# Seam between attention and the last feed-forward stage: its first chunk prepared inside attention's last step

### What is the reference?

```python
def _layernorm(x, axis=-1, eps=1e-05):
    m = jnp.mean(x, axis=axis, keepdims=True)
    v = jnp.var(x, axis=axis, keepdims=True)
    return (x - m) / jnp.sqrt(v + eps)

# attention: 16 heads of 64, each block of 128 queries sees its own and the previous block
    scores = jnp.einsum('bhnqd,bhnkd->bhnqk', qb, kcat) * scale
    attn = jax.nn.softmax(scores, axis=-1)
    ctx = jnp.einsum('bhnqk,bhnkd->bhnqd', attn, vcat)
    return merged @ Wo.T + bo

# feed-forward
    x_prev = jnp.concatenate([jnp.zeros((B, 1, C), x.dtype), x[:, :-1, :]], axis=1)
    xr = mu_r * x + (1.0 - mu_r) * x_prev
    xk = mu_k * x + (1.0 - mu_k) * x_prev
    r = jax.nn.sigmoid(jnp.einsum('btc,dc->btd', xr, W_r))
    k = jnp.einsum('btc,dc->btd', xk, W_k)
    k_act = jnp.square(jax.nn.relu(k))
    out = r * jnp.einsum('btc,dc->btd', k_act, W_v)

# the whole
    x = x + _L0_attn_a_ref(_layernorm(x, axis=-1), L0_attn_a_W, L0_attn_a_b)
    x = x + _L0_ffn_ref(_layernorm(x, axis=-1), ...)
    x = x + _L0_attn_b_ref(_layernorm(x, axis=-1), ...)
    x = x + _L0_ffn_ref(_layernorm(x, axis=-1), ...)
```

### What was edited?

The load of the last stage's first chunk moves in SyncE's list from behind step 62's third probability transpose to ahead of it. On VectorE its moments move to the head of attention's last step, its shift between step 63's third low half and first context, its key mixes ahead of the third context and its receptance mixes ahead of the fourth; one residual (block 59) moves behind the two low halves. On TensorE its transposes move from behind the last value product to between the second one and an output projection. On ScalarE the last context's high half moves from ahead of the copies behind to behind the chunk's two high halves. On TensorE the chunk's receptance moves from behind the last four output projections to ahead of them. No work is added or taken away.

```diff
@@ -459,11 +459,14 @@
             if side is not None:
                 side.vector(dve, c)
 
+        def first_mixed(m):
+            for k in ((1, 0), (0, 1))[m == R]:
+                mixed(0, m, k)
+
         def opening(residual):
-            for m, k in sorted(MIX_NTH, key=MIX_NTH.get):
-                mixed(0, m, k)
             low_of(0, K)
             low_of(0, R)
+            residual(past.STEPS - 5)
             moments(1)
             shift_of(1)
             moments(2)
@@ -473,7 +476,7 @@
                 mixed(1, m, k)
             shift_of(2)
 
-        return step, moments, shift_of, opening
+        return step, moments, shift_of, lambda: first_mixed(K), lambda: first_mixed(R), opening
 
     def scalar(act_e):
         need = Need(act_e)
@@ -604,16 +607,16 @@
         def early(context_high):
             normalize(0, 0)
             normalize(0, 1)
-            context_high()
             edge(0)
             behind_of(0, R, 1)
             behind_of(0, K, 1)
             behind_of(0, R, 0)
             behind_of(0, K, 0)
-
-        def opening():
             high_of(0, K)
             high_of(0, R)
+            context_high()
+
+        def opening():
             normalize(1, 0)
             normalize(1, 1)
             relu_of(0, 0)
@@ -726,14 +729,14 @@
         def opening(output):
             keys_of(0, 0)
             keys_of(0, 1)
+            receptance(0, 1)
+            receptance(0, 0)
             output(past.STEPS - 4)
             output(past.STEPS - 3)
             transposes(1, 1)
             transposes(1, 0)
             output(past.STEPS - 2)
             output(past.STEPS - 1)
-            receptance(0, 1)
-            receptance(0, 0)
 
         return step, opening
 
@@ -1139,7 +1142,7 @@
             sp.dma_start(bv_cols[:, :], bv).then_inc(const_in, 16)
             sp.dma_start(out_bias[:, :], bo.partition_broadcast(P)).then_inc(const_in, 16)
 
-        def at_step(t):
+        def at_step(t, ahead_of_third=None):
             S, g = divmod(t, NG)
             turn_p(t - 1, 3)
             if t == -4:
@@ -1147,6 +1150,8 @@
             turn_context(t - 2)
             turn_p(t, 0)
             turn_p(t, 1)
+            if ahead_of_third is not None:
+                ahead_of_third()
             turn_p(t, 2)
             if t + 6 >= SB:
                 turn_x(t + 6)
@@ -1428,8 +1433,9 @@
             key_product(t + 2, 2)
             p_low_of(t, 3)
 
-        def last_step(next_moments, next_shift):
+        def last_step(next_moments, next_shift, next_keys_mixed, next_receptance_mixed):
             t = STEPS - 1
+            next_moments(0)
             tops(t, 0)
             tops(t, 1)
             context(t - 1, 1)
@@ -1440,15 +1446,15 @@
             tops(t, 3)
             context(t - 1, 3)
             p_low_of(t, 2)
+            next_shift(0)
             context(t, 0)
             p_low_of(t, 3)
             context(t, 1)
             residual(t - 5)
-            next_moments(0)
+            next_keys_mixed()
             context(t, 2)
-            next_shift(0)
+            next_receptance_mixed()
             context(t, 3)
-            residual(t - 4)
 
         return first_moments, first_shift, first_low, wide_bias, output_bias, at_step, last_step, residual
 
@@ -1753,7 +1759,7 @@
             keys_of(t + 2, 0)
             values_product(t, 1)
 
-        def last_step():
+        def last_step(next_transposes):
             t = STEPS - 1
             scores(t, 1)
             values_product(t - 1, 2)
@@ -1761,6 +1767,7 @@
             values_product(t, 0)
             output(t - 5)
             values_product(t, 1)
+            next_transposes()
             output(t - 4)
             values_product(t, 2)
             values_product(t, 3)
@@ -1810,9 +1817,9 @@
                 at(t)
             for c in range(15, END):
                 f1(c)
-            for t in range(-3, LAST - 7):
+            for t in range(-3, LAST - 8):
                 at(t)
-            f2(-4)
+            at(LAST - 8, lambda: f2(-4))
             for t in range(LAST - 7, LAST - 5):
                 at(t)
             for c in range(-3, -1):
@@ -1855,10 +1862,10 @@
 
         @block.vector
         def _(dve):
-            f1, _, _, _ = ffn1.vector(dve)
+            f1, _, _, _, _, _ = ffn1.vector(dve)
             (first_moments, first_shift, first_low, wide_bias, output_bias, at, last_step,
              residual) = attn.vector(dve)
-            f2, moments, shift_of, f2_opening = ffn2.vector(dve)
+            f2, moments, shift_of, keys_mixed, receptance_mixed, f2_opening = ffn2.vector(dve)
             for c in range(-4, 14):
                 f1(c)
             first_moments()
@@ -1874,7 +1881,7 @@
             output_bias()
             for t in range(0, LAST - 7):
                 at(t)
-            last_step(moments, shift_of)
+            last_step(moments, shift_of, keys_mixed, receptance_mixed)
             f2_opening(residual)
             residual(attn.STEPS - 2)
             residual(attn.STEPS - 1)
@@ -1908,8 +1915,7 @@
             bias_product()
             for t in range(-8, LAST - 7):
                 at(t)
-            last_step()
-            f2(-1)
+            last_step(lambda: f2(-1))
             f2_opening(output)
             for c in range(1, END):
                 f2(c)
```

### What did one profiled run look like?

The page is one execution under the profiler, slowest core; times in us unless marked ns, Lnnn a source line. Parts: engine busy times, 40 slices in busy tenths (PEclk is TensorE's granted clock), DMA queues, the critical chain, the costliest instruction groups (busy, mean ns, idle before and its releaser), DMA issues. The chain is left out here.

```text
span 1602.3 us, 46976 instructions
## 1 busy us (share of the span) xinstructions
PE 1492.1 (93%) x16866; PEld 1142.8 (71%) x16866; DVE 1402.0 (88%) x3859; ACT 1324.3 (83%) x2442; POOL 1141.7 (71%) x911
## 2 busy tenths in 40 slices
PE   5999978899999999999999999999999999779998
PEld 4888745577777677766767777767776777668887
DVE  5999668999999999999999999999998999857885
ACT  5999768888888888888888888888888888749996
POOL 4665367778787887878787878787888777623443
PEclk8999989999999999999999999999999999979999
DMA  5232338899999999999999999999999998962331
GB/s 213 93 123 92 103 68 141 163 175 175 182 176 173 172 171 172 176 180 177 171 174 169 169 183 178 173 178 176 168 166 172 173 164 163 173 148 83 107 108 67
DMA packets 729886, 247.94 MB, mean 155 GB/s; under 512 B 689588, under 2 KB 716472, under 8 KB 729656
## 3 DMA queue, kind: packets, MB, share of 16 engines
q1 hardware_dynamic: 711816, 228.93, 75.8%
q10 hardware_dynamic: 17840, 16.00, 3.7%
HBM read 47.73 MB, written 25.17 MB: 45 GB/s over the span
## 5 line engine op out<-in xcount | busy, mean ns | idle before, releaser
L1302 DVE CUSTOM_DVE_ANT_0 at_prob<-banks,at_masks,pre_s_scale 128x256 f32<-128x256 f32 (+1 forms) x1024 | 421.2, 472 | 27.8 <-PE banks L1733 10.9
L1465 ACT ACTIVATE at_prob<-at_prob,at_top 128x256 f32<-128x256 f32 (+1 forms) x1024 | 428.3, 490 | 15.9 <-DVE at_top L1302 13.4
L1314 DVE TENSOR_TENSOR at_halves<-at_prob,at_halves 128x1024 f16<-128x1024 f32 (+1 forms) x256 | 330.7, 1292 | 3.1 <-ACT at_halves L1474 3.1
L1618 PE MATMUL banks<-at_xt,pre_w_h 128*128 128x512 f16 x1024 | 297.1, 382 | 12.1 <-ACT at_v_l L1493 9.1
L1733 PE MATMUL banks<-at_kt,at_qt 32*128 32x256 f32 (+1 forms) x4096 | 251.1, 381 | 40.9 <-POOL at_qt L1204 20.1
L1733 PEld LDWEIGHTS banks<-at_kt,at_qt 32*128 32x128 f32 x4096 | 197.0, 185 | 102.1 <-issue 97.6
L1474 ACT ACTIVATE at_halves<-at_prob 128x1024 f16<-128x1024 f32 (+1 forms) x256 | 263.3, 1029 | 6.1
L1194 POOL TENSOR_TENSOR at_kt<-at_k_by 128x512 f32<-128x512 f32 x128 | 173.8, 1358 | 65.4 <-DVE at_halves L1314 62.1
L1184 POOL TENSOR_TENSOR at_q_by<-at_q_first,at_tables 128x512 f32<-128x512 f32 x128 | 175.5, 1376 | 61.8 <-DVE at_halves L1314 59.6
L1689 PE MATMUL banks<-at_v_h,at_pt 128*128 128x65 f16 x1984 | 208.0, 195 | 10.1 <-DMA at_pt<-at_halves 7.0
L1689 PEld LDWEIGHTS banks<-at_v_h,at_pt 128*128 128x128 f16 x1984 | 182.0, 98 | 44.7 <-issue 23.0
(11 more groups left out here) (123 smaller groups left out, 3317.5 us busy)
## 6 DMA issues: line engine op xcount, KB each, us to landing
f_x<-in_x SPq DMA_DIRECT2D x16, 512.0 KB, 3.7
x_after_ffn<-f_x SPq DMA_DIRECT2D x16, 512.0 KB, 2.7
f_x<-x_after_attention SPq DMA_DIRECT2D x16, 512.0 KB, 4.3
out_x<-f_x SPq DMA_DIRECT2D x16, 512.0 KB, 3.0
at_x_res<-x_after_ffn ACTq DMA_DIRECT2D x61, 128.0 KB, 2.6
x_after_attention<-at_x_res ACTq DMA_DIRECT2D x58, 128.0 KB, 2.0
at_x_ln<-x_after_ffn SPq DMA_DIRECT2D x32, 128.0 KB, 3.0
at_tables<-in_cos SPq DMA_DIRECT2D x16, 256.0 KB, 3.5
```

The source lines that it names most:

```text
L1302: last = nc.vector.tensor_tensor_reduce(out=prob[:, n % 2, h, low:2 * P], in0=s_ps[:, h, n % 2 * 2 * P + low:(n % 2 + 1) * 2 * P], in1=mas ...
L1314: nc.vector.tensor_tensor(parts[:, 1, :, :], prob[:, n % 2, :, keys_from(t, b):2 * P], parts[:, 0, :, :], ALU.subtract).then_inc(p_low, 1)
L1465: last = nc.scalar.activation(at, at, ACT.Exp, bias=top[:, n % 2, h:h + 1], scale=-1.0)
L1618: last = nc.tensor.matmul(pr_ps[:, half, :].rearrange("p (b t) -> p b t", b=SB), w[wp][:, k, at:at + P], xt[:, r, :, xp, k, :], start=n == ...
```

### How long did it take before?

| | |
|---|---|
| time, median of 3 | 1607.46 us (1604.61 to 1608.63) |
| the profiled execution | 1604.13 us, span 1602.3 us |
| TensorE busy | 1492.1 us, 93% |
| VectorE busy | 1402.0 us, 88% |
| ScalarE busy | 1324.3 us, 83% |
| GpSimd busy | 1141.7 us, 71% |
| TensorE busy by slices 34 to 40 of 40 | 9, 9, 7, 7, 9, 9, 8 tenths |

### Did it help?

The kernel needs nearly the same time, 0.34% less.

The changed kernel takes 1601.76 us (median, 1599.58 to 1603.56); the kernel before, timed beside it, 1608.05 us (1603.72 to 1609.73). The ratio is 0.9966, with a 95% interval from 0.9957 to 0.9974: 5.5 us faster, between 4.2 and 6.9. The profiled execution took 1603.56 us, span 1601.8 us, and the one of before 1604.13 us, span 1602.3 us. So the two profiles lie only 0.5 us apart, and the absolute times of their rows have to be read with care: the common part ahead of the border was some 2.3 us later in the profile of the changed kernel. Where it matters I count from an instruction that both have, the first scores of attention's last step (step 63) on TensorE: 1388.63 us in the profile before, 1390.96 us in the one after.

What follows compares the result with a forecast made beforehand. The prediction took a chain, not an engine, to bound the kernel at the border. Keys 8.2 us earlier, less 1.0 for receptance, plus 0.5 for the load, gave 7.7 us: 1607.5 to 1599.8 us, range 1596.5 to 1603.5.

Steps and rivals of the forecast that it cites:

- the border is bound by a chain: At the border, GpSimd's standard deviation awaits VectorE's moments (1409.67 us), delaying step 62's low half, its DMA and the last high half.
- the tail behind attention's last context goes: Between the last context product and first keys: only one key low half remains, 1.2 of the 2.43 us.
- the last context ends only 0.9 us later: On VectorE: transposes and two receptance mixes now precede the last context product, moving its end from 1415.7 to 1416.6 us.
- 8.2 us: First keys of the last stage on TensorE: start at 1417.8 instead of 1426.06 us, 8.2 us earlier.
- its way to the slower side: Head of step 63: moments wait for their load, hold back scores and probability transposes; whole gain eaten, 1609 us.
- 0.5 us from the earlier load: In the DMA queue: the earlier load leaves a gap for the transposes, worth about 0.5 us.
- 1 us off for the receptance: Last stage: receptance no longer covers the chain between the second chunk's transposes and keys; 1 us taken off the gain.
- The clock, the open term: TensorE at the keys: if it keeps its full clock through them, the gain is up to 2 us larger.

### Why was the prediction right, and which of its steps failed?

The prediction named 1599.8 us, with a range of 1596.5 to 1603.5 and 0.80 for faster by over 0.3%; the kernel took 1601.76 us, 0.34% faster. Direction and range held, and the gain of 5.5 us is about 70% of the 7.7 forecast. The 0.3% was passed only narrowly (0.34%, with an interval from 0.26% to 0.43%), and the range held with some luck: the steps as the profiles show them, counted from the first scores of attention's last step (step 63), add up to 2.8 us (9.17 for the shorter tail, less 4.35 for the later last context, less 1.37 and 0.62 behind the first keys), which would be 1604.7 us, outside the range. Point by point:

**Right: the border is bound by a chain.** The forecast read that GpSimd's list, in which the first chunk's standard deviation stood in front of the low half of step 62's context, held up the last context's high half. With only that pair swapped in the kernel before, the low half started 6.6 us earlier, the keys 3.1 us earlier, and the kernel gained 3.5 us (1.8 to 5.3). The Trainium skill (PSUM — Partial Sum Buffer, Engine vs sequencer instructions) says that the queues of ScalarE, VectorE and GpSimd are strictly first in, first out; this trace agrees, with the low half at 1412.77 us, at the end of the standard deviation, though its own input, the high half of ScalarE, was ready at 1405.66 us:

```profile
1404.62 1.04 ACT L1513 ACTIVATE at_c_halves<-at_ctx 128x1024 f16<-128x1024 f32 x1
...
1411.75 1.02 POOL L319 TENSOR_TENSOR f_rstd<-f_veps,f_power 128x4 f32<-128x4 f32 x1
```

**Right: the tail behind attention's last context goes.** It was forecast to shrink to one low half of the key mix, 1.2 us. From the end of VectorE's last context product to TensorE's first keys of the last stage it was 10.36 us before and is 1.19 us after. This is the main cause of the measured gain. Moving load, moments and shift alone left 6.85 us of that tail and gained 1.4 us (0.0 to 2.9); the transposes, the mixes and the last high half had to leave it too.

**Wrong: the last context ends only 0.9 us later.** This is the step that was mis-sized. It counted only the transposes and two mixes in front of the last context. With the moments moved behind the first two score reductions of the step it is about right (the last context ends at 28.75 and 27.73 us in two profiles, 1.68 and 0.66 us later than before); with the moments at the head of the step, as in the changed kernel, it is not. Counted from step 63's first scores the last context ends 4.35 us later (31.42 instead of 27.07), 2.93 us later in a second profile of the same kernel. The moments at the head of the step wait 1.25 us for their load and work 1.8 us ahead of the score reductions; the second scores then wait 4.57 us instead of 2.70, and run at the lower clock, 3.80 us instead of 2.01. The first probability transpose of the step is issued 3.1 us later, with the DMA engines idle. With the moments behind the reductions the keys start at 29.94 and 28.92 us instead of 37.43, 7.5 to 8.5 us earlier than before: what had been forecast as 8.2 us. The changed kernel reaches only 4.8 and 6.2 us. The prediction had this mechanism as its way to the slower side, as all or nothing; it happened in part.

**Right for the queue, not collected: 0.5 us from the earlier load.** The load was issued 3.6 us earlier against the scores, and SyncE's queue came free for step 63's first transpose 8.51 us after the first scores instead of 9.50. But in the changed kernel that transpose then waits 4.2 us for a value product on TensorE, which the moments had made late, and is issued after 12.72 us. With the moments behind the first two reductions the queue came free after 8.93 and 8.97 us; in the second of these profiles the transpose followed at once, at 9.06 us instead of 9.60, the 0.5 us forecast, and in the first it waited for TensorE, at the lower clock there, until 10.06 us.

**Somewhat low: 1 us off for the receptance.** From the first keys to the second chunk's keys it is 21.82 us instead of 20.45 (22.73 in the second profile of the changed kernel, where the keys ran wholly at the lower clock), so 1.4 to 2.3 us are lost there: without the receptance behind the second chunk's transposes TensorE waits 0.67 us for the last residual and 0.20 us for the low half. Another 0.6 us is lost behind that. Its new place still pays, as forecast: with it put back TensorE idled 2.86 us for the last context's turn and the gain fell from 5.5 (4.2 to 6.9) to 3.1 us (1.6 to 4.7).

**The clock, the open term.** Before, TensorE idled 6.98 us ahead of the keys and was granted 0.50 of its full clock, so 1.2 GHz, from 1424 to 1430 us; after, it idled 2.03 us and was granted 0.72 there. The keys took 4.73 us before and 4.45 us after, up to the next group, and 5.28 us in the second profile of the changed kernel, at a granted 0.50, so nothing like the 2 us named came; at the head of step 63 the clock cost 1.8 us instead. The Trainium skill (TensorE: Matmul & The Clock Gate, Part 1: The HAM clock gate) says that a TensorE that has been idle is granted half its clock; the second scores, at 3.80 us and a granted 0.50 behind 4.57 us of idling, agree.

**What stays open.** From the first scores of step 63 to the end, the profiles show a gain of 2.8 and 3.3 us, the times 5.5 and 5.0. There is only one profile of before. Its part ahead of step 63 ran short (its last high half in step 62 starts at 1387.91 us; the seven other profiles, alike up to there but for the load, have it between 1387.80 and 1392.06 us, 1389.89 on average), which is why the whole spans differ by only 0.5 us. But the distances from the first scores leave that part out, so it does not explain this difference, which was not located. Nor was it settled in time whether the moments' place costs what the profiles say: side by side the two kernels took 1601.34 and 1601.32 us.

### What carries over to other kernels?

When work of the next stage is pulled into the last step of this one, look at what stands behind it in the same list. A piece of 1.8 us at the head of a step that feeds others made the next transpose 3.1 us late, because it also waited for its load and because TensorE ran behind it at the lower clock; two pieces further down in the list the last context ended 2.3 to 2.7 us sooner in the profiles, though timed side by side the two kernels were alike. And before moving much, look for an engine whose list blocks a ready piece behind a waiting one: here swapping one such pair gave 3.5 us (1.8 to 5.3), where the whole change gave 5.5 (4.2 to 6.9).

### What did the runs show of the hardware?

The lower clock did not follow the length of the idle time ahead of an instruction alone: behind 2.70 us of idling the second scores of step 63 took 2.01 us (granted 1.00) before the change and in one profile with the moments moved behind the reductions, and 3.16 us (granted 0.61) in the other.
